# Gate logits ahead of the recurrent keys' group products, and the keys' units on other steps of the recurrence

### Which function is being tuned?

```python
h = tok(x)                                  # (8, 2048, 64)
h = h + attn(layernorm(h))
h = h + ffn(layernorm(h))

# attn: the 8 rows of x are the steps s of the scan, the 2048 positions the batch
def rec_step(carry, inp):                   # q, k, v, beta have such a scan too, with its own keys
    R, h = carry
    zt, kt, vt, bt = inp
    q_rec = softmax(h)
    v_old = einsum('bhij,bhj->bhi', R, kt)
    R = R + (bt * (vt - v_old))[..., :, None] * kt[..., None, :]
    h = zt + einsum('bhij,bhj->bhi', R, q_rec)
    return (R, h), h

# ffn
gate_logits = x @ gate_w + gate_b
topk_vals, topk_idx = top_k(gate_logits, 2)
topk_w = softmax(topk_vals)
h = relu(einsum('bsh,ehf->bsef', x, w1) + b1)
expert_out = einsum('bsef,efh->bseh', h, w2) + b2
y = x + sum(topk_w * expert_out[topk_idx])
out = layernorm(y) * gamma + beta
```

### What was edited?

TensorE forms the logits (transposes of `xf`, then the product with the gate's weights) ahead of the recurrent keys' group products instead of behind them; the transpose of the finished gates stays behind them, in a function of its own. ScalarE takes the transposed `xf` in the new place, and the ring's order follows. VectorE runs `init` and `front` of a later tile ahead of `keys`. The four `gram` units of the next tile stand in the second, fourth, sixth and seventh step instead of the third to sixth, and values and pairs move to make room.

```diff
 BESIDE = [[("v", 0), ("v", 1), ("rv", 0)],
-          [("v", 2), ("v", 3), ("rv", 1)],
-          [("gram", 0), ("v", 4)],
-          [("gram", 1), ("v", 5)],
+          [("gram", 0), ("v", 2)],
+          [("v", 3), ("rv", 1)],
+          [("gram", 1), ("v", 4)],
+          [("v", 5), ("rv", 2), ("rv", 3)],
           [("gram", 2), ("v", 6)],
           [("gram", 3), ("v", 7)],
-          [("rv", 2), ("rv", 3)],
           []]
 def ring_order(back, own, ahead):
-    return (BACK1 * back + RKT * own + KEYS1 * ahead + (RGRAM[0] + RGRAM[1]) * own + BACK2 * back + KEYS2 * ahead
-            + (AHEAD + OWN) * ahead)
+    return (BACK1 * back + RKT * own + KEYS1 * ahead + BACK2[:2] * back + (RGRAM[0] + RGRAM[1]) * own + BACK2[2:] * back
+            + KEYS2 * ahead + (AHEAD + OWN) * ahead)
 # VectorE, iteration
-                run(chain(init(t), keys, front(t + 2) if ahead else (), r_dot(t), r_delta(t)))
+                run(chain(init(t), front(t + 2) if ahead else (), keys, r_dot(t), r_delta(t)))
 # TensorE, gate_logits
                 mm.then_inc(vec_full, 1)
+
+            def gates_turned(t):
                 done(pe, "gates", t + 1)
                 event(t + 1, "gT", 0, lambda ps: T_.transpose(ps[:, 0:P], g[:].rearrange("p e a q -> p (e a q)"), ident[:]))
 # TensorE, iteration
                     for p in range(2):
                         keys(t + 1, p)
+                if not first:
+                    gate_logits(t - 1)
                 for u in range(R_UNITS):
                     rgram_of(t, u)
...
                 if not first:
-                    gate_logits(t - 1)
+                    gates_turned(t - 1)
 # ScalarE, iteration
                         keys_taken(t + 1, p)
+                if not first:
+                    xf_taken(t - 1)
                 for u in range(R_UNITS):
                     rgram_taken(t, u)
                 if not first:
-                    xf_taken(t - 1)
                     gates_taken(t - 1)
```

More of the change, by code:

```diff
@@ L1479, in _ @@
             gate_logits(NT - 1)
+            gates_turned(NT - 1)
             experts(NT - 1)
```

### What did one profiled run look like?

How to read it: one execution, slowest core, us unless ns; L and a number is a source line. 1 busy time by engine, 2 the same in 40 slices (tenths; PEclk the granted TensorE clock), 3 DMA queues, 4 the chain that set the end, 5 groups by cost and what they waited for, 6 DMA issues and landing times.

```text
span 2600.3 us, 46394 instructions
## 1 busy us (share of the span) xinstructions
PE 1935.2 (74%) x18098; PEld 1214.0 (47%) x18098; DVE 2028.4 (78%) x4543; ACT 999.8 (38%) x2112; POOL 351.1 (14%) x261
## 2 busy tenths in 40 slices
PE   6855759688696959688796869687786969687765
PEld 4632644536272635536272635446362635445351
DVE  4749867879697978879797977778796978869681
ACT  3432234344343434344343334344343444343212
POOL 0000002030201102030202012030202112030303
PEclk9955779889796969789797969789796969798887
DMA  3000012020202111020202111020202111120202
GB/s 79 1 3 22 17 27 54 16 71 20 74 22 58 38 34 48 22 70 19 74 22 66 30 42 42 22 69 19 73 22 66 30 42 42 35 57 24 72 1 74
DMA packets 125387, 105.18 MB, mean 40 GB/s; under 512 B 59118, under 2 KB 92175, under 8 KB 124945
## 3 DMA queue, kind: packets, MB, share of 16 engines
q1 hardware_dynamic: 125170, 102.22, 15.5%
HBM read 84.31 MB, written 17.83 MB: 39 GB/s over the span
## 4 chain that ended last, share of the span: by engine, by line
PE 46%; DVE 27%; ACT 12%; DMA 6%; issue 4%; SPq 4%; POOL 2%; DVEq 0%; POOLq 0%; ACTq 0%
PE l_pair L1391 9%; PE h_ps L1344 9%; PE y_ps L1405 7%; DVE prod L935 5%; PE ring_ps L1185 5%; DVE qd L939 4%; DVE prod L954 3%; DMA gb<-g_rows 3%; SPq L473 3%; DVE zprod L915 2%; PE vec_ps L1317 2%; PE ring_ps L1217 2%; POOL gx L548 2%; DMA gram_rows<-exT 1%; PE h_ps L1291 1%
## 5 line engine op out<-in xcount | busy, mean ns | idle before, releaser
L548 POOL TENSOR_TENSOR gx<-xT,gb 128x512 f32<-128x512 f32 x256 | 350.3, 1371 | 2230.0 <-DMA gb<-g_rows 1692.1
L1391 PE MATMUL l_pair<-gx,w 64*128 64x512 f32 x1024 | 321.1, 702 | 94.2 <-POOL gx L548 51.6
L1651 ACT ACTIVATE hT<-l_pair 128x1024 f32<-128x1024 f32 x256 | 263.9, 1031 | 283.6 <-PE l_pair L1391 283.6
L1344 PE MATMUL h_ps<-prod,ident 128*128 128x128 f32 x2304 | 296.3, 284 | 74.2 <-DVE prod L954 74.2
L1344 PEld LDWEIGHTS h_ps<-prod,ident 128*128 128x128 f32 x2304 | 275.0, 196 | 96.9 <-DVE prod L954 89.6
L915 DVE TENSOR_TENSOR zprod<-dots,u 128x128 f32<-128x128 f32 (+7 forms) x256 | 186.1, 768 | 154.9 <-PE h_ps L1344 153.5
L1344 PE MATMUL h_ps<-zprod,ident 128*128 128x128 f32 x2304 | 293.4, 282 | 12.8 <-DVE zprod L915 11.5
L1344 PEld LDWEIGHTS h_ps<-zprod,ident 128*128 128x128 f32 x2304 | 269.2, 193 | 63.9 <-issue 43.8
L935 DVE TENSOR_TENSOR prod<-rk,eh 128x384 f32<-128x384 f32 (+6 forms) x224 | 268.3, 1239 | 31.8 <-ACT eh L1704 31.8
L1405 PE MATMUL y_ps<-hT,w 128*64 128x512 f32 x1024 | 289.4, 645 | 0.1
L1391 PEld LDWEIGHTS l_pair<-gx,w 64*128 64x128 f32 x1024 | 89.0, 203 | 257.4 <-issue 162.0
(11 more groups left out here) (214 smaller groups left out, 3133.5 us busy)
## 6 DMA issues: line engine op xcount, KB each, us to landing
gb<-g_rows SPq DMA_DIRECT2D x256, 256.0 KB, 4.1
raw<-gram_rows SPq DMA_DIRECT2D x128, 64.0 KB, 2.3
gram_rows<-exT SPq DMA_DIRECT2D x496, 16.0 KB, 1.8
out_h<-h_all SPq DMA_DIRECT2D x16, 256.0 KB, 2.8
rraw<-rgram_rows SPq DMA_DIRECT2D x112, 32.0 KB, 2.2
rgram_rows<-hs SPq DMA_DIRECT2D x128, 16.0 KB, 1.8
rgram_rows<-prod SPq DMA_DIRECT2D x128, 16.0 KB, 1.8
kqT<-in_dft SPq DMA_DIRECT2D x1, 1536.0 KB
```

The costliest lines, as they stand in the source:

```text
L548: pool.tensor_tensor(gx[e % 2][:], xT[:], gb[slot][:, e % CHUNK, :], ALU.mult).then_inc(gx_ready, 1)
L1344: mm = T_.matmul(h_ps[half][:, 0:HH * DH], ident[:], src[:, half * HH:(half + 1) * HH, j, :], start=(j == 0 and not last), stop=(j == m - ...
L1391: mm = T_.matmul(l1_ps[a], w1[rows, e, :], gx[e % 2][rows, :], start=True, stop=True)
L1651: S.activation(hT[e % 2][:], l1_pair[:], ACT.Relu).then_inc(hT_ready, 1)
```

### What were the times without the change?

| what | value |
|---|---|
| time, median of 3 | 2614.18 us |
| the profiled execution's own time | 2602.36 us |
| its span | 2600.3 us |
| TensorE matmuls busy | 1935.2 us, 74% |
| VectorE busy | 2028.4 us, 78% |
| ScalarE busy | 999.8 us, 38% |
| GpSimd busy | 351.1 us, 14% |
| mean granted TensorE clock | 0.838 |
| VectorE idle until the logits (L987) | 147.2 us, 16 times |
| GpSimd idle until gate rows are loaded (L548) | 1692.1 us |

### What did the forecast say?

The stretch ahead of the recurrence was taken as bound by a chain through SyncE's queue; 14 tiles at +5.6 us and about +12 for the last gave +90 us, some us more for TensorE's clock; predicted 2700 us, range 2668 to 2728.

### Did it help?

Change in run time: +4.0%.

The kernel after takes 2722.39 us (median of 4 runs, 2717.56 to 2722.99) against 2615.73 us for the kernel before beside it: 1.0404 times as long, 95% interval 1.0386 to 1.0422, or +106.7 us. The profiled execution took 2722.99 us, its span is 2720.9 us. That of the kernel before (2602.36 us, span 2600.3 us) was 13 us shorter than the median of the kernel's runs, so that the two traces differ by 120.6 us, more than the medians do.

A forecast was written before the change was run, and what follows sets the result against it.

The forecast's parts named there:

- the keys' units: Steps of the recurrence: +1.5 us in the second, -0.9 in the third, -0.6 for a store wait gone; taken to cancel.
- The main cause: SyncE's queue ahead of the recurrence: gate rows leave 5.6 us later however early the gates are turned; +90 us in all.
- The delay per tile: Ahead of the recurrence: group products and their stores 6.1 us later, gate rows 5.6 us later, in 14 tiles.
- VectorE's gain: VectorE ahead of the recurrence: starts the gates 5.8 us earlier, but the gain becomes a longer wait.
- the gates' gain: Turned gates come about 3.7 us earlier, not 5.8, as ScalarE reaches their exponential only after the groups' copies.
- The strongest way to the other side: Gate rows follow the gates, not SyncE's queue: every tile gains 3.7 us, 2558 us; chance of faster 0.07.
- The last tile: No next tile's keys stand ahead of its group products, so it is delayed by more: about +12 us.
- The clock ahead of the recurrence: TensorE's longer pause ahead of the experts may keep its clock low one slot more: some us in all.

### Why was the prediction right?

The prediction was 2700 us, range 2668 to 2728, with 0.90 on slower; measured were 2722.39 us, +106.7 us where +84 had been forecast. Its own sum, +90 us for the later gate rows and nothing for the keys' units, gives 2704 us.

**The main cause, that early gates don't help because their rows leave later, was right.** The gate rows' store stands in SyncE's queue behind the stores and reloads of the recurrent keys. In the kernel before, queue and gates were ready within half a microsecond of each other: the reloads were issued until 1250.0 us, the gates were turned at 1250.4, and the rows left at 1250.46. With the logits ahead of the group products, the queue's work starts 6.1 us later and the gates stand behind it: in the kernel after they are turned at 1295.50 us and their rows leave at 1305.34, and the experts and the recurrence start 5.7 us later in a tile. Two runs show that this wait is the cause. With the gate rows and the first reloads moved ahead of the second unit of key stores, and nothing else changed, the kernel after went from 2722.4 to 2574.6 us. The same edit in the kernel before changed nothing (ratio 1.0011, interval 0.9995 to 1.0026), since there the gates themselves were late.

The trace says how a queue holds up work that is ready. Of the 9.8 us, 3.8 pass until the last key store is issued (1294.35 + 4.96 = 1299.31), 1.2 until the first reload (1300.52), 4.4 with the reloads and 0.4 behind them. In the 1.2 us SyncE waits for the stores to land, and issues nothing, though the gates are ready. The Trainium skill, "DMA: Bandwidth & Descriptors", section "Anatomy of one DMA — SWDGE (gpsimd) path", says of a wait for a semaphore that it takes place on the issuing sequencer before dispatch, while the DMA engines just consume their queues. That section is on transfers issued by GpSimd; for the issuing side this trace shows the same on SyncE, which waited here 16 times, 1.2 us each, ahead of the first reload.

**The delay per tile was right.** Forecast were key stores 6.1 us later and gate rows 5.6 us later; the means of eight tiles are 6.1 us (25.9 to 32.0 us into the tile) and 5.6 us (43.06 to 48.63). The gates were to be turned 3.7 us earlier, and were turned 4.0 us earlier (39.0 instead of 43.0 us into the tile). The first sum of the recurrence came 5.7 us later. With the logits ahead as the only edit it came 5.7 us later too, and the kernel took 73 us more than the kernel before. The number of such tiles was one too high: the sum counts 14 ahead of the last. In the two traces the first tile did not grow, the second grew by 1.4 us, and the next 13 by 7.8 us each on average.

**VectorE's gain became a wait, as forecast.** It waits 3.66 us for the logits in a middle tile, where it waited 9.45 us, and is ready for the recurrence 10.5 us earlier (58.1 instead of 68.6 us into the tile). All of it goes into the wait for TensorE's first sum: 24.48 us in the tile shown, where it was 6.77 us. Only about 5.8 of the 10.5 us are the earlier logits. The prediction did not have the rest: VectorE's busy time falls by 66 us in all, some 4.4 us a tile, as its work no longer coincides with GpSimd's products. An instruction on 128x256 elements took 1.66 us beside a product of GpSimd and takes 0.59 us with GpSimd idle. Of the gates' gain, ScalarE took its part, as forecast: VectorE waited 2.19 us for the gates' exponential, which ScalarE forms behind the copies of the group products.

**The strongest way to the other side did not come about in this kernel, but its condition was named rightly.** It was that the gate rows follow the gates and not the queue: 2558 us. Once the queue was reordered so that they do, 2574.6 us were measured.

**The last tile was right.** It was put at +12 us. In the kernel after its gate rows left 11.8 us later into the tile (48.9 instead of 37.1 us), and from its start to the end of the launch it took 12.3 us more (240.2 instead of 227.9 us). With the logits ahead as the only edit it took 8.8 us more (236.7 us).

**The mis-sized term: the keys' units.** The prediction let their costs and gains cancel (+1.5, -0.9, -0.6 us in the second, third and fourth step). Those three did cancel: the means of the eight tiles are +1.7, -1.1 and -0.7 us. What was missed comes behind them. In the sixth step VectorE waits 1.05 us for TensorE, which is late by the two pairs of products moved into the fifth (this work took 2.3 us from 1377.97 in the kernel after and 0.7 us from 1322.52 in its place in the kernel before): +1.2 us in every tile. And in the fifth step, which has lost its unit's group products, TensorE now pauses for 2.2 us between its two sums. In 7 of the 13 tiles from the third on the granted clock fell behind this pause, and VectorE's fifth step took 1.5 to 1.6 us longer. The same 20 products of the second sum in a tile with the fall and in one without, and the stretch of the first (columns as below; the granted clock is 0.52, and 1.00 from 1215 to 1219 us):

```profile
1219.32 4.03 PE L1346 MATMUL h_ps<-prod,ident 128*128 128x128 f32 x20 [2.21 <-DVE prod L954]
...
1373.47 2.50 PE L1346 MATMUL h_ps<-prod,ident 128*128 128x128 f32 x20 [2.21 <-DVE prod L954]
```

```profile
1219.00:1222.40 3.40, 3.08 (x14) 3.08 (x15) 3.02 (x5) 0.00 (x0) 0.00 (x0) 0.52 0.00 0
```

None of the 13 tiles of the kernel before has such a fall, and 6 of 13 have one with the units' new steps alone. Why the clock falls in some tiles and not in others with the same pause stays open. Together the recurrence grew by 1.9 us a tile, from 69.4 to 71.3 us, and 15 tiles make 28 us. With the units' new steps alone the kernel took 2626.1 us, 13 us more than before by the medians (ratio 1.0054), with 1.7 us more in the recurrence, of which 0.2 us came back ahead of it. So this term was put at nothing and cost 13 us by medians, up to 28 us by the tiles. It doesn't settle the 22 us between forecast and result: by medians the logits' part alone came 17 us under its +90, and the two parts leave 20 us of the whole unexplained. That the total came within 22 us of the forecast is in part luck: terms on both sides of it made up for each other.

**The clock ahead of the recurrence: no part of it.** The prediction allowed for one more slot of experts at the low clock. TensorE's granted clock by stretch (columns: stretch, its length, busy times of PE, PEld, DVE, ACT and POOL, granted clock, DMA share, GB/s), before and then after:

```profile
1229.20:1258.80 29.60, 12.16 (x279) 7.80 (x279) 17.93 (x41) 9.15 (x20) 1.77 (x2) 0.50 0.22 56
1258.80:1282.60 23.80, 21.71 (x84) 6.05 (x84) 16.41 (x34) 9.40 (x10) 12.24 (x10) 0.85 0.36 92
```

```profile
1284.30:1314.00 29.70, 9.02 (x265) 5.29 (x265) 26.11 (x62) 8.60 (x18) 1.28 (x2) 0.50 0.22 56
1314.00:1338.10 24.10, 21.97 (x85) 6.29 (x85) 0.13 (x1) 9.10 (x9) 12.21 (x10) 0.84 0.33 89
```

In both kernels it is 0.50, the lower of its two levels, 1.2 GHz, from ahead of the first group product until some experts have run, and the nine slots of experts take 23.8 and 24.1 us. The lower mean clock of the whole run (0.824 instead of 0.838) goes with the longer stretch in which TensorE waits ahead of the experts at that level; the 0.3 us of the nine slots are all that it can have cost there.

### What carries over to other kernels?

Before an engine's work is put earlier, ask what its result has to pass on its way out: a queue that several chains share serves them in the program's order, and what stands ahead of it may be made later by the same edit. Where two inputs of a stage come within half a microsecond of each other, as here the gates and the free queue, moving one alone can gain nothing, and moving it at the other's cost loses the full amount; they have to be moved together. Here the early logits alone cost 2.9%. The whole change cost 4.0%, and gained 1.5% over the kernel before once the gate rows stood ahead of the second half of the key stores. And work that is moved out of a gap in an engine's chain of sums can cost as much as work that is moved into one: the fifth step, left without its unit, took 1.6 us longer in about half of the tiles, where the granted clock fell to 0.5.

### What did the runs show of the hardware?

How long the issue of a transfer held SyncE's queue hardly depended on its bytes. Of the transfers for the recurrent keys, 8 stores of 16 KB took 4.96 us (0.62 us each; the 8 ahead of them took 5.71 us) and 7 reloads of 32 KB 4.39 us (0.63 us each). With the gate rows moved ahead in the queue, 4 reloads of 256 KB took 2.58 us (0.65 us each). The one store of the gate rows, 64 KB, took less, 0.32 or 0.53 us. So the 23 small transfers for the recurrent keys held the queue for 15 us a tile, and for 16 to 17 us with the waits between them, with 0.5 MB in all. The gates had to wait for their count rather than for their bytes.

VectorE's instructions took longer beside GpSimd's. In the kernel before, the 128x512 product of L745 ran beside a product of GpSimd in most tiles and took 1.52 us on average; in the kernel after, where GpSimd stood idle at that time, the mean of the same product is 0.69 us.
